# The router's shares spread over partitions by masked products on TensorE instead of DMA transfers, in an eight-core fusion encoder

## The chip, the cores and the metric

The kernel runs on all eight cores of one Trainium2 chip. Each core does four of the 32 images, with the same program and without exchange. The time is device time in microseconds of the slowest core; the span of a core is what lies between its first and its last instruction.

## What is computed

Patches of 8 by 8 pixels are embedded to 64 features, 32 text tokens are put behind them (816 tokens per image), then come one attention layer of one head and one mixture of experts, both with a layer norm ahead and a residual.

```python
h = tok(x, W, b)                                  # 784 tokens of 64 features
h = concatenate([h, txt], axis=1)                 # 816 tokens
h = h + attn(layernorm(h), Wq, bq, Wk, bk, Wv, bv)

def ffn(features):                                # h = h + ffn(layernorm(h))
    rh = relu(features @ router_w1 + router_b1)
    expert_logits = softmax(rh @ router_w2 + router_b2)
    top_w, top_i = top_k(expert_logits, 2)        # 2 of 6 experts
    routing_weights = softmax(top_w)
    h1 = relu(einsum('bsd,edh->bseh', features, expert_w1) + expert_b1)
    h2 = relu(einsum('bseh,ehf->bsef', h1, expert_w2) + expert_b2)
    expert_out = einsum('bsef,efo->bseo', h2, expert_w3) + expert_b3
    return sum(take(expert_out, top_i) * routing_weights)
```

All six experts are computed for all tokens; their second layer's output is multiplied by the token's share of that expert (zero for four of six).

## The kernel before

A token is at home in one of 102 rows, in one of 8 groups (4 tiles `t` by 2 halves `h`). For the products an image is turned: 64 features by two halves fill the 128 partitions, and 408 tokens (half an image) stand along the free side. The stages of an image `b`, by the names in the code: `embed`, `total1`/`subtract1`/`square1`/`variance1`/`root1`/`norm1` (layer norm), `norm1_turned`, `query`, `scores` with `row_maximum` on VectorE (seven tiles of 128 queries by 816 keys), `diagonal` and `shift` (the maxima put onto the queries' columns), `scores_t`, `exps`, `attend`, `attn`, then `total2` to `norm2`, `norm2_turned`, `router`, `logits`, the routing, and for each of three pairs `q` of experts `hidden1`, `hidden2`, `scale_pair`, `expert_out`; last `moe`, `back`, `add_moe` and `store`.

Each engine goes through a list of calls written out by hand (`scores(1, 3)`, `attend(0, 2)`, ...), in order, and waits at a call until its inputs are there. The four images are interleaved in these lists. A second table, `BANK_USES`, says which of the eight PSUM banks each result of TensorE takes and in which order; a product waits until the bank's last reader is done.

The routing (`route(b, k)`, 21 steps on VectorE on tiles of 102 by 48 or less, with two exponentials on ScalarE between) ends in `wts`, 102 rows by 6 experts by 8 groups. How `wts` reaches `scale_pair` is what the change is about. Before: `weights_turned` turns it on TensorE to 48 rows by 102 columns, `weights_copy` puts it into `shares_t`, and `send_shares` on SyncE's queue writes it to DRAM (`share_rows`), waits until it has landed, and reads it back six times, each time with every row broadcast to 64 partitions (`spread`, 128 by 816 floats for each pair). `scale_pair` (line 1606) multiplies each of two experts' 128 by 408 results by it. `expert_bias` adds the third layer's biases, weighted by the same shares, with 8 small products per image (line 931).

## Time and profile before

| | us |
|---|---|
| time, median of 3 runs (lowest, highest) | 146.62 (146.2, 153.85) |
| the profiled execution: its time | 145.94 |
| its span (slowest core, core 3) | 143.9 |
| spans of the eight cores | 137.5 to 143.9 |
| TensorE busy | 124.1 (86%) |
| VectorE busy | 88.3 (61%) |
| ScalarE busy | 61.8 (43%) |
| GpSimd busy | 55.9 (39%) |
| 24 transfers `spread<-share_rows`, 204 KB each | 4.4 median from issue to landing |

The profiled execution took 2.04 us more than the span of its slowest core. TensorE's busy time counts each matmul from start to end, though they overlap, so a stretch in which it is full is one without waits and not one at its peak.

### The profile page before, as it was taken

To read this page: it belongs to the slowest core of one execution; us is meant where nothing else is said; L and a number is where in the kernel's file an instruction comes from. 1 tells how busy PE (TensorE), PEld (TensorE's weight loads), DVE (VectorE), ACT (ScalarE), POOL (GpSimd) and SP (SyncE) were. 2 spreads that over 40 slices of the span, in tenths; PEclk is the share of its full clock that TensorE was granted. 3 is DMA by queue.
4 is the path that set the end of the run, shared out by engine and by line. 5 is a ranking of instruction groups with operands and counts; after the bars stand their busy time and mean duration, and the time that the engine had idled before them with its cause. 6 is when DMAs were issued, how large, how long until landed. Compare 5 with 4: busy or idle time off the path is not lost.

```text
span 143.9 us, 2442 instructions; the slowest of 8 cores (137.5 to 143.9 us)
## 1 busy us (share of the span) xinstructions
PE 124.1 (86%) x833; PEld 64.9 (45%) x833; DVE 88.3 (61%) x197; ACT 61.8 (43%) x112; POOL 55.9 (39%) x72
## 2 busy tenths in 40 slices
PE   6589659999999969999999998997996998995740
PEld 2469335444338424465434664454641473442120
DVE  0642466703874057765795899629987896934650
ACT  3303802458317935149803667643734466001010
POOL 8039596694277993739064230900310000000000
PEclk9965955559999999999999999999999999999686
DMA  5861303101012002200000000028477029388202
GB/s 125 148 228 35 81 11 72 34 5 23 6 29 60 5 0 58 58 2 0 7 0 0 0 0 5 0 45 225 94 172 177 3 41 250 72 189 194 86 21 95
DMA packets 11551, 9.55 MB, mean 66 GB/s; under 512 B 7542, under 2 KB 10167, under 8 KB 11536
## 3 DMA queue, kind: packets, MB, share of 16 engines
q1 hardware_dynamic: 11244, 9.17, 26.7%
q10 hardware_dynamic: 296, 0.23, 0.6%
q8 instruction: 7, 0.11, 0.4%
q14 instruction: 4, 0.03, 0.1%
HBM read 7.65 MB, written 1.75 MB: 65 GB/s over the span
## 4 chain that ended last, share of the span: by engine, by line
PE 46%; DMA 18%; DVE 13%; SPq 7%; issue 5%; ACT 4%; POOL 3%; DVEq 0%; POOLq 0%
PE work L845 12%; PE work L832 10%; DMA share_rows<-shares_t 8%; PE work L812 7%; DMA spread<-share_rows 6%; SPq L540 6%; DMA patches<-in_patches 4%; PE work L777 4%; PE work L787 2%; DVE minus_max L1473 2%; PE work L943 2%; ACT probs L1224 2%; PE work L822 2%; DVE scaled L1606 2%; PE work L858 1%
## 5 line engine op out<-in xcount | busy, mean ns | idle before, releaser
L1473 DVE TENSOR_REDUCE minus_max<-work 128x1 f32<-128x816 f32 (+1 forms) x28 | 27.5, 1002 | 13.4 <-PE work L812 13.3
L1224 ACT ACTIVATE probs<-work 128x816 f32<-128x816 f32 (+1 forms) x28 | 22.5, 853 | 10.5 <-PE work L832 10.4
L582 POOL TENSOR_TENSOR rstd<-var,minus_half 102x8 f32<-102x8 f32 (+1 forms) x9 | 13.6, 1514 | 29.1 <-DVE var L1450 29.1
L832 PE MATMUL work<-shifted,x 64*128 64x408 f32 x112 | 24.6, 561 | 0.3 <-ACT probs L1224 0.2
L845 PE MATMUL work<-probs,keys 128*64 128x408 f32 x112 | 21.8, 516 | 0.5 <-ACT probs L1224 0.5
L1606 DVE SCALAR_TENSOR_TENSOR scaled<-work,minus_b,spread 128x408 f32<-128x408 f32 x24 | 14.2, 637 | 6.2 <-issue 4.4
L812 PE MATMUL work<-x_hi,query_hi 64*128 64x408 f32 x56 | 12.8, 491 | 3.2 <-DVE minus_max L1473 1.4
L832 PEld LDWEIGHTS work<-shifted,x 64*128 64x128 f32 x112 | 11.4, 200 | 7.7 <-issue 3.3
L1287 ACT ACTIVATE act<-work 128x816 f32<-128x816 f32 x12 | 10.0, 848 | 9.6 <-PE work L907 9.6
L907 PE MATMUL work<-x,expert_w 64*64 64x408 f32 x96 | 10.7, 515 | 2.2 <-DVE scaled L1606 1.3
L943 PE MATMUL work<-scaled,late 64*64 64x408 f32 x48 | 11.5, 563 | 1.0 <-DVE scaled L1606 1.0
L845 PEld LDWEIGHTS work<-probs,keys 128*64 128x64 f32 x112 | 7.3, 136 | 10.1 <-issue 9.8
L812 PEld LDWEIGHTS work<-x_hi,query_hi 64*128 64x128 f32 x56 | 5.7, 210 | 13.2 <-issue 11.8
L943 PE MATMUL work<-scaled,other 64*64 64x408 f32 x48 | 11.5, 563 | 0.0
L572 POOL TENSOR_TENSOR max_diag<-early,minus_max 128x512 fp32r<-128x512 f32 (+2 forms) x12 | 7.7, 638 | 9.6 <-DVE minus_max L1473 8.6
L919 PE MATMUL work<-act,late 64*64 64x408 f32 x96 | 10.7, 512 | 0.0
L1417 DVE TENSOR_REDUCE total<-h 102x8 f32<-102x512 f32 (+1 forms) x9 | 5.5, 620 | 5.9 <-POOL h L484 5.9
L777 PE MATMUL work<-embed_w,patches 128*98 128x128 f32 x32 | 7.2, 406 | 1.7 <-DMA patches<-in_patches 1.7
L461 POOL TENSOR_TENSOR xn<-xc,rstd 102x512 f32<-102x512 f32 x7 | 8.3, 1189 | 0.3
L1197 ACT ACTIVATE x<-work 128x408 f32<-128x408 f32 x8 | 4.0, 510 | 10.1 <-PE work L787 10.1
L1280 ACT ACTIVATE patches<-work 128x408 f32<-128x408 f32 x4 | 2.0, 504 | 14.0 <-PE work L943 14.0
L777 PEld LDWEIGHTS work<-embed_w,patches 128*98 128x98 f32 x32 | 6.3, 266 | 2.9 <-issue 2.2
(113 smaller groups left out, 178.8 us busy)
## 6 DMA issues: line engine op xcount, KB each, us to landing
spread<-share_rows SPq DMA_DIRECT2D x24, 204.0 KB, 4.4
key_rows<-xn SPq DMA_DIRECT2D x8, 102.0 KB
out<-h SPq DMA_DIRECT2D x4, 204.0 KB
keys<-key_rows SPq DMA_DIRECT2D x4, 192.0 KB, 2.4
late<-in_late SPq DMA_DIRECT2D x1, 409.5 KB, 7.0
patches<-in_patches SPq DMA_DIRECT2D x1, 392.0 KB, 6.1
patches<-in_patches SPq DMA_DIRECT2D x2, 98.0 KB, 2.5
patches<-in_patches SPq DMA_DIRECT2D x1, 196.0 KB, 5.4
```

The lines of the kernel that those rows point to most:

```text
L582: pool.tensor_tensor(into, values, tokens_of(minus_half[:, :], b, k, p), ALU.pow).then_inc(rstd_ready[k][b], 1)
L777: mm = pe.matmul(bank(u)[0:SEEN, i * P:(i + 1) * P], patches[:, b, t * SEEN:(t + 1) * SEEN], embed_w[:, :], start=True, stop=True)
L812: mm = pe.matmul(bank(u, h)[:, 0:HALF], query_hi[rows, b % 2, t * P:(t + 1) * P], side(x1_hi[rows, b % 2, :], h), start=True, stop=True)
L832: mm = pe.matmul(bank(u, k)[:, 0:HALF], x1[rows, b % RING, t * P:(t + 1) * P], side(shifted[rows, b % 2, :], h), start=True, stop=True)
L845: mm = pe.matmul(part(u)[rows], keys[:, b % RING, t, :], side(probs[:, b % 2, t, :], h), start=(t == 0), stop=(t == NT - 1))
L907: mm = pe.matmul(bank(u, h)[HALVES[j], 0:HALF], expert_w[rows, e * D:(e + 1) * D], x2[rows, b % RING, :], start=True, stop=True)
L919: mm = pe.matmul(bank(u, j)[HALVES[c], 0:HALF], w2[rows, q, HALVES[j]], act1[rows, b % 2, q, c ^ j, :], start=True, stop=True)
L943: mm = pe.matmul(bank(u, c)[HALVES[c ^ j], 0:HALF], out_w[rows, q, :], scaled[rows, 2 * q + j, :], start=(c == 1 and q == 0), stop=(q == P ...
L1224: act.activation(into, pair(u)[0:rows], ACT.Exp, scale=SCALE).then_inc(read[u.bank], 1)
L1287: act.activation(act1[:, b % 2, q, :, :], pair(u), ACT.Relu).then_inc(read[u.bank], 1)
L1473: dve.tensor_reduce(minus_max[0:n, b, t:t + 1], pair(u)[0:n], AX.XY, ALU.max, negate=True).then_inc(read[u.bank], 1)
L1606: last = dve.scalar_tensor_tensor(out=scaled[:, e, :], in0=bank(u, j)[:, 0:HALF], scalar=minus_b2[:, q, j:j + 1], in1=spread[:, b % 2, q, ...
```

## The change

- `send_shares`, its 28 transfers (4 to DRAM, 24 back) and the DRAM tensor go. The last routing step is followed by a split of `wts` into a part rounded to fp32r and the rest (`wts_parts`, columns 0 to 47 and 64 to 111), and `weights_turned` turns both at once (112 rows). `masked_shares` on VectorE writes `shares_t` as 112 by 408: the turned shares repeated for the four tiles, and zero where a row belongs to another tile. `spread_shares(b, q)` on TensorE multiplies that by a matrix of zeros and ones, `pick_w`, two fp32r products of 112 rows by 128 by 408 for each pair, and `spread_copy(b, q)` on ScalarE copies the 128 by 816 result to `spread`. `weights_copy` goes.
- `expert_bias` becomes two fp32r products of 408 columns instead of 8 of 102.
- `pick_w` and `bias_w` are made once: `mark_experts` on VectorE, `mark_rows`, `pick` and a longer `mask_bias` on GpSimd, and four small loads on SyncE's queue ahead of `turn_keys(0)`.
- The routing has 20 steps on other intermediate values, with waits on the step that a step needs instead of on the one before; with the split it issues 21 instructions as before. The two exponentials come after steps 7 and 13 instead of 9 and 14.
- Three idle products more (`WAKING` 6 instead of 5, and two `wake` calls ahead of `query(0)`).
- `diagonal` works on four groups of tiles instead of three.
- `scaled`, `xc1` and `xn1` share one buffer, so the first `scale_pair` also waits for the last use of `xn1`.
- A new order of the calls on every engine, and a new bank plan with 12 more uses of two banks.

The core of the diff:

```diff
+PAIRED = D + SHARES
...
-WAKING = 5
-MAX_TILES = (range(0, 4), range(4, 6), range(6, NT))
+WAKING = 6
+MAX_TILES = (range(0, 2), range(2, 4), range(4, 6), range(6, NT))
...
+            sp.wait_ge(rows_zeroed, 2)
+            for at in (0, D):
+                rows = slice(at, at + SHARES)
+                sp.dma_start(row_mask[rows, :], late_in[0:SHARES, columns(LATE, "mask")]).then_inc(rows_loaded, 16)
+                sp.dma_start(raw_b3[rows, :], late_in[0:SHARES, columns(LATE, "b3")]).then_inc(rows_loaded, 16)
...
-            def send_shares(b):
-
-                k = b % 2
-                wait_read(sp, use(b, "weights"))
-                if b >= 2:
-
-                    for q in range(PAIRS):
-                        sp.wait_ge(spread_loaded[k][q], 32 * (b // 2))
-                sp.dma_start(share_rows[k].rearrange("e (g r) -> (e g) r", g=G), shares_t[:, k, :]
-                             ).then_inc(shares_stored, 16)
-                sp.wait_ge(shares_stored, 16 * (b + 1))
-                if b >= 2:
-                    for q in range(PAIRS):
-                        wait_read(sp, use(b - 2, "hidden2", q))
-                by_pair = share_rows[k].rearrange("(q j) (h n) -> q (j h) n", j=2, h=2)
-                for q in range(PAIRS):
-                    for rows, blocks in ((HALVES[0], slice(0, 4, 3)), (HALVES[1], slice(1, 3))):
-                        sp.dma_start(spread[rows, k, q, :, :],
-                                     by_pair[q, blocks, :].unsqueeze(0).broadcast_to([D, 2, HALF])
-                                     ).then_inc(spread_loaded[k][q], 16)
-
...
+            def pick(b, j):
+
+                pool.wait_ge(experts_marked, 3)
+                pool.wait_ge(rows_marked, TT)
+                shape = [P, PAIRS, D]
+                experts = row_of_expert[:, :].rearrange("p (q j) -> p q j", j=2)[:, :, j]
+                for c in range(2):
+                    pool.tensor_tensor(pick_w[:, :, j, c, :], experts.unsqueeze(2).broadcast_to(shape),
+                                       row_of_half[:, c ^ j:(c ^ j) + 1].unsqueeze(2).broadcast_to(shape), ALU.mult
+                                       ).then_inc(pick_made, 1)
...
             def mask_bias(b):
 
+                pool.wait_ge(bias_summed, 1)
                 wait_read(pool, use(b, "bias"))
-                shape = [SHARES, G, D]
-                pool.tensor_tensor(b3[:, :, :], bias_sum[:, :].unsqueeze(1).broadcast_to(shape),
-                                   mask[0:SHARES].unsqueeze(2).broadcast_to(shape), ALU.mult).then_inc(bias_made, 1)
+                pool.wait_ge(rows_marked, TT)
+                shape = [P, 2, D]
+                pool.tensor_tensor(masked_bias[:, :, :], bias_sum[:, :].unsqueeze(1).broadcast_to(shape),
+                                   row_of_half[:, :].unsqueeze(2).broadcast_to(shape), ALU.mult).then_inc(bias_made, 1)
+                pool.wait_ge(bias_made, 1)
+                pool.tensor_copy(bias_w[:, 0], masked_bias[:, :, :]).then_inc(bias_made, 1)
+                pool.wait_ge(bias_made, 2)
+                pool.tensor_tensor(bias_w[:, 1], masked_bias[:, :, :], bias_w[:, 0].bitcast(F32), ALU.subtract
+                                   ).then_inc(bias_made, 1)
 
...
-                pe.transpose(bank(u)[0:SHARES, 0:ROWS], wts[:, :, :, :].rearrange("p e h t -> p (e h t)"),
+                pe.transpose(bank(u)[0:PAIRED, 0:ROWS],
+                             wts_parts[:, :, :].rearrange("p k s -> p (k s)")[:, 0:PAIRED].bitcast(F32),
                              ident[0:ROWS, 0:ROWS]).then_inc(filled, 1)
+
+            def spread_shares(b, q):
+
+                wait_read(pe, use(b, "weights"))
+                if b == 0:
+                    pe.wait_ge(pick_made, 4)
+                u = take(b, "spread", q)
+                for j in range(2):
+                    mm = pe.matmul(bank(u, j)[:, 0:HALF], pick_w[0:PAIRED, q, j].rearrange("p c f -> p (c f)"),
+                                   shares_t[0:PAIRED, b % 2].rearrange("p t r -> p (t r)"), start=True, stop=True)
+                mm.then_inc(filled, 1)
 
...
-                    pe.wait_ge(bias_made, 1)
+                    pe.wait_ge(bias_made, 3)
                 u = take(b, "moe")
-                for t in range(TT):
-                    for c, rows in enumerate(HALVES):
-                        pe.matmul(bank(u)[rows, t * ROWS:(t + 1) * ROWS], b3[:, 2 * t + c, :],
-                                  shares_t[:, b % 2, :], start=(t == 0), stop=False)
+                for k in range(2):
+                    pe.matmul(bank(u)[:, 0:HALF], bias_w[0:PAIRED, k].rearrange("p c o -> p (c o)"),
+                              shares_t[0:PAIRED, b % 2].rearrange("p t r -> p (t r)"), start=(k == 0), stop=False)
...
-            def weights_copy(b):
-                u = use(b, "weights")
+            def spread_copy(b, q):
+                u = use(b, "spread", q)
                 wait_filled(act, u)
                 if b >= 2:
-
-                    act.wait_ge(shares_stored, 16 * (b - 1))
-                    act.wait_ge(pairs_done, PAIRS * (b - 2) + 1)
-                act.activation(shares_t[:, b % 2, :], bank(u)[0:SHARES, 0:ROWS], ACT.Copy).then_inc(read[u.bank], 1)
+                    wait_read(act, use(b - 2, "hidden2", q))
+                act.activation(spread[:, b % 2, q, :, :], pair(u), ACT.Copy).then_inc(read[u.bank], 1)
 
...
+                    after(18)
                     if b >= 1:
                         wait_filled(dve, use(b - 1, "weights"))
-                    by_row = [wsum[:, n, :, :].rearrange("p (t h) e -> p e h t", h=2) for n in range(2)]
-                    done = dve.tensor_tensor(wts[:, :, :, :], by_row[0], by_row[1], ALU.add)
+                    mixed_by_expert, share_by_expert = (x.rearrange("p (t h) e -> p e h t", h=2) for x in (
+                        mixed[:, :, :], wide(first_share[:, :], E_)))
+                    done = dve.tensor_tensor(wts[:, :, :, :], mixed_by_expert, share_by_expert, ALU.mult)
+                else:
+                    after(19)
+                    flat = wts[:, :, :, :].rearrange("p e h t -> p (e h t)")
+                    hi, lo = (wts_parts[:, i, 0:SHARES] for i in range(2))
+                    if b == 0:
+                        dve.wait_ge(rows_zeroed, 4)
+                    dve.tensor_copy(hi, flat).then_inc(wts_rounded, 1)
+                    dve.wait_ge(wts_rounded, b + 1)
+                    done = dve.tensor_tensor(lo, flat, hi.bitcast(F32), ALU.subtract)
                 done.then_inc(route_step, 1)
+
+            def masked_shares(b):
+
+                u = use(b, "weights")
+                wait_filled(dve, u)
+                dve.wait_ge(rows_marked, TT)
+                if b >= 2:
+                    wait_filled(dve, use(b - 2, "spread", PAIRS - 1))
+                    dve.wait_ge(pairs_done, PAIRS * (b - 2) + 1)
+                shape = [PAIRED, TT, ROWS]
+                dve.tensor_tensor(shares_t[0:PAIRED, b % 2], bank(u)[0:PAIRED, 0:ROWS].unsqueeze(1).broadcast_to(shape),
+                                  row_of_tile[0:PAIRED].unsqueeze(2).broadcast_to(shape), ALU.mult
+                                  ).then_inc(read[u.bank], 1)
 
             def routes(b, steps):
                 for k in steps:
...
-                dve.wait_ge(spread_loaded[b % 2][q], 32 * (b // 2 + 1))
+                    wait_filled(dve, use(IMAGES - 1, "norm1", 0))
+                    wait_filled(dve, use(IMAGES - 1, "norm1", 1))
+                    dve.wait_ge(keys_stored, 32 * IMAGES)
+                wait_read(dve, use(b, "spread", q))
```

The new order shows at three places. First TensorE at the start. Before, all four images are embedded (L777) before the first image's normed tokens are turned (L787) and its queries made (L799):

```order
L777 MATMUL work<-embed_w,patches 98x128 x4
L754 MATMUL work<-first_pack,query_pack 128x320
L745 MATMUL work<-turned_w 128x128
L777 MATMUL work<-embed_w,patches 98x128 x8
L787 MATMUL work<-early,xn 128x102 x8
L799 MATMUL work<-x,score_w 128x408 x2
L812 MATMUL work<-x_hi,query_hi 128x408 x8
L787 MATMUL work<-early,xn 128x102 x4
```

In the changed kernel the same place reads so (L833 embeds, L843 turns, L855 makes queries, L868 scores, L786 is an idle product, L816 prepares the experts' first layer):

```order
L833 MATMUL work<-embed_w,patches 98x128 x4
L809 MATMUL work<-first_pack,query_pack 128x320
L800 MATMUL work<-turned_w 128x128
L816 MATMUL work<-first_pack,query_pack 128x384
L843 MATMUL work<-early,first_rows 128x102 x8
L786 MATMUL work<-idle_w 128x512 x2
L855 MATMUL work<-x,score_w 128x408 x2
L833 MATMUL work<-embed_w,patches 98x128 x4
L868 MATMUL work<-x_hi,query_hi 128x408 x4
L833 MATMUL work<-embed_w,patches 98x128 x4
```

The embedding of images 2 and 3 has moved behind the first queries and the first scores.

Second, TensorE at the end, from the turn of the last image's shares on. Before (L895 is that turn, L907 `hidden1`, L952 `back`, L919 `hidden2`, L931 `expert_bias`, L943 `expert_out`):

```order
L895 MATMUL work<-early,wts 48x102
L907 MATMUL work<-x,expert_w 64x408 x4
L952 MATMUL work<-early,patches 102x128 x8
L919 MATMUL work<-act,late 64x408 x4
L931 MATMUL work<-shares_t,b 64x102 x8
L919 MATMUL work<-act,late 64x408 x4
```

In the changed kernel (L951 is that turn, L987 `hidden2`, L1010 `expert_out`, L975 `hidden1`, L962 `spread_shares`, L998 `expert_bias`):

```order
L951 MATMUL work<-early,wts_parts 112x102
L987 MATMUL work<-act,late 64x408 x4
L1010 MATMUL work<-first_rows,late 64x408
...
L975 MATMUL work<-x,expert_w 64x408 x4
...
L962 MATMUL work<-shares_t,pick_w 128x408 x4
L987 MATMUL work<-act,late 64x408 x8
L962 MATMUL work<-shares_t,pick_w 128x408 x2
L998 MATMUL work<-shares_t,bias_w 128x408 x2
L987 MATMUL work<-act,late 64x408 x4
```

Less work of image 2 stands behind the turn than before (one `hidden2` instead of three), and the six spread products of image 3 have come in.

Third, VectorE's last calls. Before (L1588 writes `wts` of image 3, L1614 is `moe`, L1620 `add_moe`, L1606 `scale_pair`):

```order
L1588 TENSOR_TENSOR wts<-wsum 102x48
L1614 TENSOR_TENSOR patches<-work,patches 128x408 x2
L1620 TENSOR_TENSOR h<-work,h 102x512 x2
L1606 SCALAR_TENSOR_TENSOR scaled<-work,minus_b,spread 128x408 x12
L1614 TENSOR_TENSOR patches<-work,patches 128x408 x2
```

In the changed kernel (L1697 and L1699 split the shares, L1711 is `masked_shares`, L1747 `add_moe`, L1733 `scale_pair`, L1741 `moe`):

```order
L1690 TENSOR_TENSOR wts<-mixed,first_share 102x48
L1697 CAST wts_parts<-wts 102x48
L1699 TENSOR_TENSOR wts_parts<-wts,wts_parts 102x48
L1711 TENSOR_TENSOR shares_t<-work,row_of_tile 112x408
L1747 TENSOR_TENSOR h<-work,h 102x512
L1733 SCALAR_TENSOR_TENSOR first_rows<-work,minus_b,spread 128x408 x2
L1741 TENSOR_TENSOR patches<-work,patches 128x408
L1733 SCALAR_TENSOR_TENSOR first_rows<-work,minus_b,spread 128x408 x6
```

Eight of the 24 scalings stand behind the last image's shares instead of twelve.

## Rows read from the trace of the kernel before

**Rows 1.** The page: busy time, share of the span and instructions of each engine.

```profile
PE 124.1 (86%) x833; PEld 64.9 (45%) x833; DVE 88.3 (61%) x197; ACT 61.8 (43%) x112; POOL 55.9 (39%) x72
```

**Rows 2.** The chain that ended last, its end: start us, us, what.

```profile
119.88 0.28 PE work L895
...
120.46 4.59 DMA share_rows<-shares_t
...
128.26 5.48 DMA spread<-share_rows
...
134.02 2.78 PE work L943 x16
...
138.69 0.69 DVE h L1620
```

**Rows 3.** Timeline of VectorE: the last row maximum of image 3.

```profile
79.60 0.95 DVE L1473 TENSOR_REDUCE minus_max<-work 48x1 f32<-48x816 f32 x1
```

**Rows 4.** The cores' spans and mean granted clocks: the slowest and the fastest.

```profile
core 3: 143.9 us, clock 0.907
core 7: 137.5 us, clock 0.956
```

**Rows 5.** Busy time in stretches of core 3; the granted clock stands behind POOL.

```profile
25.00:30.00 5.00, 4.99 (x14) 2.12 (x12) 2.61 (x3) 2.38 (x5) 3.43 (x7) 0.50 0.16 35
120.00:145.00 25.00, 15.62 (x153) 6.95 (x152) 11.61 (x20) 2.51 (x5) 0.00 (x0) 0.85 0.46 116
```

**Rows 6.** Groups of instructions: busy us, mean ns | idle before, releaser.

```profile
L1606 DVE SCALAR_TENSOR_TENSOR scaled<-work,minus_b,spread 128x408 f32<-128x408 f32 x24 | 14.2, 637 | 6.2 <-issue 4.4 <-PE work L919 1.5
L1224 ACT ACTIVATE probs<-work 128x816 f32<-128x816 f32 (+1 forms) x28 | 22.5, 853 | 10.5 <-PE work L832 10.4
L1496 DVE SCALAR_TENSOR_TENSOR routed<-work,routed 64x408 fp32r<-64x408 f32 x4 | 2.3, 586 | 4.1 <-ACT routed L1248 4.1
L822 PEld LDWEIGHTS work<-max_diag,all_ones 128*128 128x128 f32 x8 | 1.7, 213 | 2.7 <-issue 2.1 <-POOL max_diag L572 0.5
```

**Rows 7.** Timeline of VectorE and GpSimd: a routing step alone, one beside GpSimd.

```profile
114.11 0.21 DVE L1519 TENSOR_TENSOR tie<-lg,best 102x48 f32<-102x48 f32 x1
114.35 0.21 DVE L1522 TENSOR_TENSOR tie<-tie,late 102x48 f32<-102x48 f32 x1
...
83.82 1.25 DVE L1588 TENSOR_TENSOR wts<-wsum 102x48 f32<-102x48 f32 x1
...
83.70 1.27 POOL L484 TENSOR_TENSOR h<-xc,h 102x512 f32<-102x512 f32 x1 [2.81 <-DVE xc L1487]
```

**Rows 8.** The same chain earlier: TensorE's pieces in dense stretches.

```profile
25.14 0.64 PE work L822
...
63.56 0.69 PE work L877 x2
64.24 0.19 PE work L822
...
89.38 2.96 PE work L845 x16
```

**Rows 9.** Timeline of TensorE: two `hidden1`, then `hidden2`; a wait for GpSimd.

```profile
52.64 0.64 PE L812 MATMUL work<-x_hi,query_hi 64*128 64x408 f32 x4 [0.61 <-POOL x_hi L479]
...
98.67 1.60 PE L907 MATMUL work<-x,expert_w 64*64 64x408 f32 x16 [0.63 <-DVE xc L1487]
100.06 0.89 PE L919 MATMUL work<-act,late 64*64 64x408 f32 x8
```

**Rows 10.** Timeline of all engines at the start: start us, us, engine, line.

```profile
10.02 0.41 DVE L1450 TENSOR_REDUCE var<-sq 102x4 f32<-102x260 f32 x1
...
11.09 3.73 PE L777 MATMUL work<-embed_w,patches 128*98 128x128 f32 x16
...
11.60 1.55 POOL L461 TENSOR_TENSOR xn<-xc,rstd 102x512 f32<-102x512 f32 x1
...
14.62 0.99 PE L787 MATMUL work<-early,xn 102*128 102x102 f32 x8
```

More of the change, by code:

```diff
@@ new lines @@
+    (1, ("blend",), 2, 1),
+    (2, ("scores", 0), 3, 2),
+    (2, ("scores", 1), 6, 2),
+    (2, ("scores", 2), 3, 2),
+    (2, ("scores", 3), 6, 2),
+    (2, ("scores", 4), 4, 2),
+    (2, ("scores", 5), 6, 2),
+    (0, ("norm2",), 3, 1),
+    (3, ("norm1", 0), 2, 1),
+    (2, ("scores", 6), 4, 2),
+    (0, ("router",), 3, 1),
+    (2, ("shift", 0), 0, 1),
+    (3, ("norm1", 1), 6, 1),
+    (1, ("attn",), 4, 2),
+    (2, ("shift", 1), 1, 1),
+    (0, ("logits",), 2, 1),
+    (0, ("hidden1", 0), 6, 2),
@@ L201 @@
+    (3, ("shift", 0), 6, 1),
+    (1, ("norm2",), 2, 1),
+    (2, ("attn",), 3, 2),
+    (3, ("shift", 1), 7, 1),
+    (1, ("router",), 2, 1),
+    (3, ("scores_t", 0), 0, 2),
+    (3, ("scores_t", 1), 6, 2),
+    (3, ("scores_t", 2), 4, 2),
+    (3, ("scores_t", 3), 2, 2),
+    (3, ("scores_t", 4), 0, 2),
+    (3, ("scores_t", 5), 6, 2),
+    (0, ("weights",), 4, 1),
+    (3, ("scores_t", 6), 2, 2),
+    (0, ("spread", 0), 0, 2),
+    (1, ("logits",), 4, 1),
     (0, ("hidden1", 1), 6, 2),
-    (0, ("hidden1", 2), 3, 2),
+    (0, ("hidden1", 2), 2, 2),
@@ L220 @@
-    (1, ("moe",), 6, 2),
-    (3, ("hidden1", 0), 4, 2),
-    (3, ("hidden1", 1), 2, 2),
-    (3, ("weights",), 4, 1),
-    (3, ("hidden1", 2), 0, 2),
-    (0, ("back",), 5, 1),
-    (1, ("back",), 3, 1),
-    (2, ("hidden2", 0), 0, 2),
+    (0, ("hidden2", 1), 4, 2),
+    (0, ("spread", 1), 2, 2),
+    (2, ("norm2",), 7, 1),
+    (3, ("blend",), 6, 1),
+    (2, ("router",), 7, 1),
+    (1, ("weights",), 4, 1),
+    (3, ("attn",), 0, 2),
+    (1, ("hidden1", 0), 2, 2),
+    (2, ("logits",), 5, 1),
@@ new lines @@
+    (0, ("spread", 2), 0, 2),
+    (1, ("spread", 0), 6, 2),
+    (0, ("moe",), 2, 2),
+    (0, ("hidden2", 2), 0, 2),
+    (1, ("hidden1", 1), 6, 2),
+    (1, ("hidden2", 0), 4, 2),
+    (1, ("hidden1", 2), 6, 2),
+    (3, ("norm2",), 0, 1),
+    (1, ("spread", 1), 6, 2),
+    (3, ("router",), 4, 1),
+    (1, ("spread", 2), 0, 2),
+    (2, ("hidden1", 0), 6, 2),
+    (1, ("hidden2", 1), 2, 2),
+    (3, ("logits",), 1, 1),
+    (2, ("weights",), 0, 1),
+    (2, ("hidden1", 1), 4, 2),
+    (2, ("hidden1", 2), 2, 2),
@@ L234 @@
-    (3, ("moe",), 2, 2),
-    (2, ("back",), 7, 1),
-    (3, ("back",), 1, 1),
+    (3, ("hidden1", 2), 6, 2),
+    (3, ("spread", 0), 0, 2),
+    (3, ("spread", 1), 2, 2),
+    (3, ("hidden2", 0), 6, 2),
+    (3, ("hidden2", 1), 4, 2),
+    (3, ("spread", 2), 2, 2),
+    (3, ("moe",), 0, 2),
+    (3, ("hidden2", 2), 6, 2),
+    (1, ("back",), 5, 1),
+    (2, ("back",), 4, 1),
+    (3, ("back",), 6, 1),
 )
@@ L1051, in _ @@
             attend(2, 4)
[L1052 to L1056 removed]
             scores(3, 5)
             scores(3, 6)
+            attend(2, 5)
+            attend(2, 6)
+            shift(3, 0)
             norm2_turned(1)
[L1060 to L1061 removed]
+            attn(2)
+            shift(3, 1)
             router(1)
[L1063 to L1066 removed]
             scores_t(3, 0)
```

720 lines of the change are left out of this document (375 added, 345 removed).

## Prediction

> **What bounds the kernel now.** I read the page first: TensorE is busy 86% of the span, VectorE 61% [rows 1]. Then the chain that ended last, from its end backwards. Three marks divide the span of the slowest core, core 3. T is the end of the last row maximum of image 3, 80.55 us [rows 3]. W is the start of the last turn of the shares on TensorE, 119.88 [rows 2]. The end is 143.9 [rows 4].
>
> From W to the end, 24.0 us, the chain is a string of transfers: the shares go to DRAM (4.59), come back by six transfers one behind another, the last of them seen to land 5.48 after its issue, and only then do the last scaling and the last `expert_out` run [rows 2]. In that stretch TensorE is busy 15.6 of 25 us, VectorE 11.6 [rows 5]. So this stage is bound by transfers.
>
> From T to W (39.3 us) it is otherwise. I count what VectorE must do there in its list, at the rows' prices: a small routing step takes 0.21 and follows the one before after 0.24 [rows 7]; a scaling of a pair is two instructions of 0.64, 1.2 with what overlaps [rows 6]; an operation over about 400 to 512 columns is 0.6, as `routed` at 0.586 [rows 6]. Sum: 33.9 (worked out below). The rest, 5.4, is waiting for TensorE, GpSimd and ScalarE in turn. Neither engine alone is the bound; both are nearly full.
>
> Before T, TensorE is nearly always full, but at the start partly at half clock, 1.2 GHz: from 25 to 30 us it is busy all the time at a granted 0.50 [rows 5]. The fastest core ends 6.4 us ahead of the slowest, with a higher mean clock [rows 4].
>
> **The change part by part.**
>
> *From W to the end.* All transfers between the last shares and the last scaling go. What comes instead: the turn 0.28 [rows 2], `masked_shares` 0.6 (112 by 408 out of PSUM, nearest to `routed` [rows 6]). Meanwhile TensorE works through its list: one `hidden2`, three `expert_out`, one `hidden1`. Two `hidden1` take 1.39 from the start of the first to the start of what follows (98.67 to 100.06 [rows 9]), so 0.7 each, and I use 0.7 for `hidden2` and `expert_out` too, which issue as many columns: 5 x 0.7 = 3.5. Then two spreads of image 3. A full-height fp32r product of 408 columns is 0.19 in a dense stretch [rows 8], two make a spread: 0.38, so 0.8 for both. Two `hidden2` 1.4: 5.7 after W, with the first of them ready at about 5.0. ScalarE's copy of 816 columns is 0.85 [rows 6] and lies beside this. VectorE scales three pairs, 3.6, from 5.1 to 8.7. The last `expert_out` 0.7, ScalarE's copy 0.5, `moe` 0.6, the last `back` 0.6, `add_moe` 0.7 [rows 2]: W + 12.0 with small latencies. The last add now ends at 139.38 [rows 2] and the span 4.5 later, with the store; that stays. W to end: 16.5 instead of 24.0, a gain of 7.5.
>
> *From T to W.* Here work is pulled forward and added. VectorE, changed kernel: 71 small routing instructions (8 of image 0, 21 each of three images; the routing has one step less, the split adds one instruction, so their number stays) 17.0; six logit reads 1.4; eight pairs scaled 9.6; two `attn_rows` 1.7; thirteen operations of 0.6, 7.8; three `masked_shares` 1.8. Sum 39.3. Before it is the same without the three masks (1.8), with two pairs (2.4) and two `moe` (1.2) less: 33.9. TensorE, changed kernel: seven units of `scores_t` and nine of `attend` at 0.74 (four units 2.96 [rows 8]) 11.8; ten `hidden1`, eight `hidden2`, six `expert_out` at 0.7, 16.8; three `router` at 0.69 [rows 8] 2.1; nine spreads and three bias sums at 0.38, 4.6; small ones (turns, `attn`, `logits`, `back`), thirteen at up to 0.5, as the turn of half an image at the start [rows 10], about 5. Sum 40.3, of which the last scores stand about 1 before T: 39.3. Both engines thus need the whole of what the stretch takes now, and they wait for each other: VectorE for the turn of the shares (in TensorE's list behind the sixth `scores_t`), TensorE's `logits(3)` and its last turn for VectorE. Before, the waits were 5.4; I take 5. T to W: 44.3 instead of 39.3, a loss of 5.0.
>
> *The start.* TensorE embeds images 2 and 3 from 11.09, and only at 14.62 turns image 0, whose normed rows were ready at 13.15 [rows 10]. Those in turn came late because the second variance (10.02 [rows 10]) stood behind the bias of image 1. In the new order variance and both embeddings step aside, and `prepare_expert` (about 1.2 at half clock) comes in: the turn can start near 12.4, 2.2 earlier. The embedding of image 2, 1.9 at half clock (half of 3.73 [rows 10]), now stands between the queries and the first scores, where TensorE waits for ScalarE's copy (0.85 [rows 6]) and the latencies around it anyway: some 0.7 back. Gain 1.5, between 0 and 2.5, since on other cores the transfers of the patches land at other times. The idle products lie in the wait for the copies of image 0: nothing, or 0.4 each at half clock if the copies come sooner. The four small loads are issued before the keys of image 0 are normed; their cover gone, keys would come late, but they are first wanted far later.
>
> *The middle.* Moved in ahead of T: the embedding of image 3 (0.9) and one `hidden1` (0.7), out: one `attend` (0.7). Loss 0.9. The new order on GpSimd puts `round1(2)` and the keys of image 1 sooner, for which TensorE waits at 52.64 and just after [rows 9]: gain 1.2. A denser start should shorten the half-clock stretch: all of it gone would give back half of some 7 us of dense work, 3.7; I take 1.5. Net gain 1.8. GpSimd's new pieces (four marks, four `pick`, three of `mask_bias` for one of 512 columns) are small and have its idle time as cover. One of them can hold up VectorE, however: `wts` took 1.25 beside GpSimd's residual, against some 0.24 [rows 7]. I put no more than 1 on this, both ways.
>
> The Trainium skill (SBUF — State Buffer, "SBUF: two separate sides") states that VectorE and GpSimd share one pair of ports as an exclusive lock, taken also by a VectorE operation with two SBUF inputs; the row of 1.25 agrees with it. By that rule a masking that reads PSUM and one SBUF tile is not held up, while routing steps are, once each.
>
> Sum: 7.5 - 5.0 + 1.5 + 1.8 = 5.8 less: 143.9 - 5.8 = 138.1 of span, and with the 2.04 between span and time 140.1. I say 140.0. The profiled execution (145.94) lies 0.7 under the median of the runs.
>
> **The rivals.**
>
> *B, the start does more.* Clock high through the whole of the start (2.2 more) and waits from T to W of 2 instead of 5, since none hangs on a transfer any more: 134.8. For it: core 7 has the same work and loses less to the clock [rows 4]. Against: the row maxima still pace the first scores at 1 us each, so TensorE is again idle in between. Chance 0.2.
>
> *C, what is gained behind W is given back before it.* Twelve copies of 0.85 (10.2 us, [rows 6]) enter ScalarE's list ahead of `relu1`s and exponentials, and VectorE's list alternates routing and scaling, so it waits for either. With waits of 9 instead of 5 and no gain at the start: 145.5, within 2%. Chance 0.2.
>
> *D, the full-height products cost more than 0.19.* If a weight load (0.213 [rows 6]) is not covered by the product before it, each takes 0.40; 32 of them (24 spreads, 8 biases) add 6.7: 146.7, no change. Against it, the product of 0.19 stands between two other full-height ones [rows 8], and there is no room in it for a load. Chance 0.04. The Trainium skill (TensorE: Matmul & The Clock Gate, "The mechanism") speaks for this rival: a weight load overlaps a running product when the row groups differ; the piece of 0.19 does not agree.
>
> *E, slower.* TensorE's clock falls to half in the last third, where products and scalings alternate. A full-height product then takes 0.64 [rows 8]: 32 x 0.45 = 14.4 on the path, 154. It turns slower than before by 2% once each costs 0.3 more than 0.19, about 0.5. For it: from 120 on the clock is already 0.85 on average, and the last sixteen pieces of `expert_out` take 2.78 [rows 5, 2]. Against: that is behind waits for transfers, which go. Chance 0.06.
>
> The Trainium skill (same page, "What's actually happening") states that the clock is halved after idleness and restored by steady work; core 3's rows agree in kind. By it the end would run at full clock once the waits are gone, against E.
>
> **How the numbers follow.** Forecast 0.5, B 0.2, C 0.2, D 0.04, E 0.06. A measurement tells about 2% from no change, here 143.7 and 149.6. Faster: 0.5 + 0.2 + 0.07 of C = 0.77; same: 0.13 + 0.04 = 0.17; slower 0.06. The range goes from B's 134.8, a little under, to C's 145.5: 134.5 to 145.5.
>
> **What would show it.** After the last turn of the shares 16 to 17 us remain, not 24, without DMA but the stores. From the last row maximum to that turn 44 us, not 39, with VectorE busy about 39 of them; 40 would speak for B, 48 for C. Spread products 0.38 a pair in a dense stretch. First turn of normed rows (now at 14.62 [rows 10]) near 12.4 where the patches land alike. I am wrong if the stretch before the last turn grows by more than the 7.5, or if the half-clock stretch moves to where work is dense.

## The result, and the profile after

The changed kernel is faster: 0.937 times the kernel before, 95% interval 0.926 to 0.948. Its lowest runs took 136.95 and 137.21 us, the second of them profiled. In some executions, here and in the experiments, two or more cores ran at a mean clock of 0.78 to 0.89 throughout; such cores and the times of such executions enter no comparison below, and e5, which had no other execution, is given no time.

The page after, busy time by engine ([rows 1] before):

```profile
PE 124.9 (92%) x810; PEld 64.2 (47%) x810; DVE 88.2 (65%) x205; ACT 70.3 (52%) x120; POOL 59.0 (44%) x90
```

The cores' spans and clocks, the fastest and the slowest of after ([rows 4] before):

```profile
core 2: 131.4 us, clock 0.990
core 3: 135.4 us, clock 0.977
```

TensorE's busy time hardly changed, 124.9 for 124.1 us; the span around it shrank by 8.5. I use the marks of the prediction and one more: F, the start of the first row maximum. On core 3 of both:

| core 3 | before | predicted | after |
|---|---|---|---|
| start to F | 19.25 | | 18.33 |
| F to T | 61.3 | | 56.9 |
| start to T | 80.55 | 77.25 | 75.2 |
| T to W | 39.3 | 44.3 | 41.7 |
| W to end | 24.0 | 16.5 | 18.45 |
| span | 143.9 | 138.1 | 135.4 |
| time | 145.94 | 140.0 | 137.21 |

Busy time of core 3 after, from F to T, T to W, W to the last add, and to the end; the granted clock stands behind POOL:

```profile
18.30:75.20 56.90, 54.94 (x321) 27.68 (x319) 38.36 (x60) 30.92 (x53) 43.06 (x60) 0.97 0.10 23
75.20:116.95 41.75, 41.15 (x327) 21.23 (x326) 34.11 (x114) 27.53 (x47) 5.87 (x5) 1.00 0.01 1
116.95:130.50 13.55, 12.11 (x110) 5.52 (x108) 8.91 (x15) 4.85 (x7) 0.00 (x0) 1.00 0.11 32
130.50:135.40 4.90, 0.00 (x0) 0.00 (x0) 0.00 (x0) 0.00 (x0) 0.00 (x0) 0.71 0.27 86
```

Read the second row first: from T to W TensorE is busy 41.15 of 41.75 us and VectorE only 34.11. TensorE's list is now the bound from F until a few microseconds ahead of the last add. The chain that ended last shows it behind W ([rows 2] before):

```profile
116.32 0.42 PE work L962 x2
116.74 0.38 PE work L998 x2
117.11 0.09 PE work L951
117.20 0.85 PE work L987 x8
118.05 1.37 PE work L1010 x16
119.42 0.69 PE work L975 x8
120.11 0.69 PE work L1010 x8
120.79 0.93 PE work L962 x4
121.72 1.53 PE work L987 x16
123.25 0.57 PE work L962 x2
123.83 0.37 PE work L998 x2
124.19 0.85 PE work L987 x8
125.04 1.37 PE work L1010 x16
126.41 0.58 PE work L1019 x4
126.99 0.89 PE work L1010 x8
...
127.90 0.52 ACT patches L1359
...
128.44 0.59 DVE patches L1741
...
129.08 0.66 PE work L1019 x4
...
129.77 0.69 DVE h L1747
```

No transfer is in it. L962 are the spread products, L998 the bias sums, L951 the turn, L975 `hidden1`, L987 `hidden2`, L1010 `expert_out`, L1019 `back`. Two spread or bias products directly behind full-height ones take 0.37 to 0.42, for a forecast 0.38; the first two behind products of 64 rows take 0.57. The way back costs as well: eight 64-row products take 0.69 (119.42), but 0.85 directly behind full-height ones (117.20, 124.19).

TensorE at the start on core 3, before, then after (start, duration of a group, how many, idle time ahead of it):

```profile
16.45 0.96 PE L799 MATMUL work<-x,score_w 64*128 64x408 f32 x4 [0.85 <-ACT x L1197]
18.50 1.05 PE L812 MATMUL work<-x_hi,query_hi 64*128 64x408 f32 x4 [1.09 <-issue]
20.40 0.71 PE L812 MATMUL work<-x_hi,query_hi 64*128 64x408 f32 x2 [0.85 <-DVE minus_max L1473]
...
22.82 0.71 PE L812 MATMUL work<-x_hi,query_hi 64*128 64x408 f32 x2
```

```profile
15.07 1.67 PE L855 MATMUL work<-x,score_w 64*128 64x408 f32 x4
16.67 1.12 PE L833 MATMUL work<-embed_w,patches 128*98 128x128 f32 x8
17.84 0.64 PE L868 MATMUL work<-x_hi,query_hi 64*128 64x408 f32 x4
18.41 1.12 PE L833 MATMUL work<-embed_w,patches 128*98 128x128 f32 x8
19.48 0.46 PE L868 MATMUL work<-x_hi,query_hi 64*128 64x408 f32 x2
20.40 0.45 PE L868 MATMUL work<-x_hi,query_hi 64*128 64x408 f32 x2 [0.46 <-DVE minus_max L1573]
```

A pair of score products takes 0.71 before and 0.45 after. Before, TensorE stood still 0.85, 1.09 and 0.85 us in a row around the first scores and then worked at the lower clock (1.2 GHz) until about 31; the last 0.71 pair of image 0 ends at 26.4. After, the embeddings of images 2 and 3 (L833) fill these places, and from 16.67 on the products shown run at 2.4 GHz. Not all that follows does: on cores 1, 3 and 7 of this execution the clock fell once more, for some 3 us behind 23 (granted 0.65 from 24 to 28 on core 3), and from F to T they took 56.9 us, the other five 55.7.

### The profile page after: what moved, and what is told of

Its sections match the earlier page's. It is cut to its first block, busy times and chain, and to the rows that moved or that the text cites. A ratio compares the mean times of both kernels' runs of the same rounds, so it can differ in the third digit from the quotient of the medians.

```text
span 135.4 us, 2422 instructions; the slowest of 8 cores (131.4 to 135.4 us)
## 1 busy us (share of the span) xinstructions
PE 124.9 (92%) x810; PEld 64.2 (47%) x810; DVE 88.2 (65%) x205; ACT 70.3 (52%) x120; POOL 59.0 (44%) x90
## 4 chain that ended last, share of the span: by engine, by line
PE 73%; DVE 10%; ACT 5%; issue 3%; DMA 3%; POOL 0%; SPq 0%; DVEq 0%; ACTq 0%; POOLq 0%
PE work L888 15%; PE work L901 15%; PE work L987 5%; PE work L1010 5%; PE work L868 5%; PE work L975 4%; DVE minus_max L1573 4%; PE work L833 3%; DMA patches<-in_patches 3%; PE work L962 3%; PE work L855 3%; PE work L933 3%; ACT probs L1305 2%; DVE first_rows L1733 2%; PE work L914 2%
## 5 line engine op out<-in xcount | busy, mean ns | idle before, releaser
L888 PE MATMUL work<-shifted,x 64*128 64x408 f32 x112 | 23.3, 536 | 0.9 <-ACT probs L1305 0.7
L1733 DVE SCALAR_TENSOR_TENSOR first_rows<-work,minus_b,spread 128x408 f32<-128x408 f32 x24 | 14.1, 634 | 1.6 <-PE work L987 0.8
L868 PE MATMUL work<-x_hi,query_hi 64*128 64x408 f32 x56 | 12.2, 458 | 0.9 <-DVE minus_max L1573 0.6
L586 POOL TENSOR_TENSOR max_diag<-early,minus_max 128x256 fp32r<-128x256 f32 (+1 forms) x16 | 8.4, 525 | 8.0 <-DVE minus_max L1573 6.1
L1344 ACT ACTIVATE spread<-work 128x816 f32<-128x816 f32 x12 | 9.9, 847 | 1.7 <-PE work L962 1.6
L975 PE MATMUL work<-x,expert_w 64*64 64x408 f32 x96 | 10.3, 515 | 0.2 <-DVE first_rows L1733 0.2
L987 PE MATMUL work<-act,late 64*64 64x408 f32 x96 | 10.2, 509 | 0.0
L1010 PE MATMUL work<-first_rows,late 64*64 64x408 f32 x48 | 10.2, 509 | 0.0
L1010 PE MATMUL work<-first_rows,other 64*64 64x408 f32 x48 | 10.1, 509 | 0.0
L1550 DVE TENSOR_REDUCE var<-sq 102x8 f32<-102x520 f32 (+1 forms) x9 | 5.7, 630 | 6.5 <-ACT sq L1262 6.2
L1312 ACT ACTIVATE blend_t<-work 128x408 f32<-128x408 f32 x4 | 2.0, 512 | 14.2 <-PE work L901 14.2
L868 PEld LDWEIGHTS work<-x_hi,query_hi 64*128 64x128 f32 x56 | 5.3, 185 | 7.9 <-issue 7.0
L495 POOL TENSOR_TENSOR first_rows<-first_rows,rstd 102x512 f32<-102x512 f32 x7 | 7.8, 1118 | 0.3
L962 PE MATMUL work<-shares_t,pick_w 112*128 112x408 f32 x24 | 7.1, 392 | 0.2 <-DVE xc L1587 0.2
```

What stands on the lines that cost most here:

```text
L868: mm = pe.matmul(bank(u, h)[:, 0:HALF], query_hi[rows, b % 2, t * P:(t + 1) * P], side(x1_hi[rows, b % 2, :], h), start=True, stop=True)
L888: mm = pe.matmul(bank(u, k)[:, 0:HALF], x1[rows, b % RING, t * P:(t + 1) * P], side(shifted[rows, b % 2, :], h), start=True, stop=True)
L962: mm = pe.matmul(bank(u, j)[:, 0:HALF], pick_w[0:PAIRED, q, j].rearrange("p c f -> p (c f)"), shares_t[0:PAIRED, b % 2].rearrange("p t r - ...
L975: mm = pe.matmul(bank(u, h)[HALVES[j], 0:HALF], expert_w[rows, e * D:(e + 1) * D], x2[rows, b % RING, :], start=True, stop=True)
L987: mm = pe.matmul(bank(u, j)[HALVES[c], 0:HALF], w2[rows, q, HALVES[j]], act1[rows, b % 2, q, c ^ j, :], start=True, stop=True)
L1010: mm = pe.matmul(bank(u, c)[HALVES[c ^ j], 0:HALF], out_w[rows, q, :], scaled[rows, 2 * q + j, :], start=(c == 1 and q == 0), stop=(q == P ...
```

## The experiments

Each row gives medians over the cores of the profiled execution, in the marks above (for e9 and e11 over cores 0 to 3). The times are the lowest of each kernel's runs, mostly of a single execution; the kernel before had between 145.9 and 147.9 as its lowest beside them, and differences under 1 us say little.

| kernel | F | F–T | T–W | W–end | lowest time |
|---|---|---|---|---|---|
| before | 18.5 | 61.1 | 39.0 | 22.8 | 145.9 to 147.9 |
| changed | 17.7 | 55.7 | 41.7 | 18.5 | 136.95 |
| changed, again (a0) | 18.5 | 55.7 | 41.7 | 18.6 | 138.01 |
| e1 no idle products | 19.4 | 56.0 | 41.8 | 18.6 | 137.7 |
| e2 embeddings first | 19.9 | 57.9 | 41.7 | 18.5 | 142.09 |
| e3 transfers | 18.5 | 55.7 | 47.2 | 20.9 | 145.63 |
| e4 before, idle products | 17.8 | 61.2 | 39.1 | 24.1 | 145.88 |
| e5 spread twice | 17.6 | 55.7 | 44.4 | 19.6 | |
| e6 chained routing waits | 16.9 | 55.7 | 42.3 | 18.5 | 138.01 |
| e7 before, four groups | 18.9 | 60.6 | 39.4 | 24.5 | 147.24 |
| e8 e2 with idle in the gaps | 18.5 | 56.2 | 41.8 | 18.7 | 140.07 |
| e9 before, embeddings later | 19.7 | 71.6 | 39.8 | 23.4 | 158.6 |
| e10 idle while loading | 15.7 | 56.2 | 41.7 | 18.5 | 136.49 |
| e11 before, idle in the gaps | 19.1 | 59.3 | 39.5 | 26.0 | 147.7 |

F moves with the arrival of the patches, by 2 to 6 us between the cores of one execution. T–W and W–end vary little between the cores of a kernel that has no transfer of shares (41.7 to 41.8 and 18.5 to 18.9 after). Where it has them W–end varies more: 22.8, 24.1 and 24.5 in before, e4 and e7, whose edits leave the end alone.

### Transfers or order: e3

The changed kernel's lists, routing and start, with the shares sent by transfers again.

```diff
-            spread_shares(0, 0)
...
-                act.activation(spread[:, b % 2, q, :, :], pair(u), ACT.Copy).then_inc(read[u.bank], 1)
+            send_shares(0)
+            send_shares(1)
+            send_shares(2)
+            send_shares(3)
```

> The new order, routing and start, but the shares again spread by transfers as before (no masked shares, no spread products or copies, the old small bias products). Theory A (the transfers cost what stands behind the last turn of the shares): from that turn to the end about 24 us instead of 18.5, the stretch ahead of it 39.5 instead of 42, time 140 to 142. Theory B (the order alone would have hidden them): time 137 within 1, and the stretch behind the last turn near 18.

Measured 0.979 (0.961 to 0.998) of the kernel before, lowest 145.63. Beside it the changed kernel took 138.01 and the one before 147.94: of 9.9 us, 7.6 are lost again. By the marks 5.4 of them lie ahead of W and 2.4 behind it. Waits of core 5 from T to W: engine, line, what for, total, times, longest.

```profile
DVE first_rows L1701 <- DMA spread<-share_rows: 7.7, 2, 4.3
```

Theory A holds in that the transfers cost what the order alone would not have hidden, but its places were wrong: it had 5.5 us behind W, where 2.4 were found, and a shorter stretch ahead of W, which grew by 5.5 instead. In this order VectorE waits for them already there, 3.4 to 7.7 us on the eight cores. The order does not hide the transfers, it relies on their absence.

### What a spread costs: e5

```diff
-                for j in range(2):
+                for j in (0, 1, 0, 1):
                     mm = pe.matmul(bank(u, j)[:, 0:HALF], pick_w[0:PAIRED, q, j]
```

> The changed kernel with each spread product issued twice into the same bank: 24 more full-height products of 408 columns, 18 of them before W, 6 behind. Theory P: at 0.19 us each in sequence, T to W grows from 41.8 by 3.4 to 45.2, W to end from 18.5 by 1.1 to 19.6, in all 4.6. If each costs 0.40, as rival D of the prediction had it, 7.2 and 2.4, in all 9.6. Rival V (VectorE and ScalarE pace T to W, and TensorE has room): T to W grows by less than 1.

T to W grew by 2.6, for 3.4 expected, and W to end by 1.1: 0.18 each for the 6 behind W, and 0.15 each for the 18 ahead of it, where TensorE's 0.6 us of idle time took up some. From T to W on core 3, but for its last 0.05 us:

```profile
72.60:116.90 44.30, 44.15 (x345) 24.68 (x344) 33.72 (x113) 27.57 (x47) 5.86 (x5) 1.00 0.00 1
```

TensorE is the bound there: added work lengthens the stretch, and VectorE's busy time does not grow (33.7, for 34.1 in the changed kernel). Rival V falls, rival D's 0.40 too. What remains of D is the entry of 0.19, as long as one weight load (187 ns as the median, line L962), when 64-row products stand ahead; the chain above shows it at 123.25, and 0.17 of it at 120.79. The return of 0.16 to 64-row products comes on top. The Trainium skill (TensorE: Matmul & The Clock Gate, "The mechanism") states that weight loads are pulled ahead when the row groups don't conflict, or when the load goes to the background weight buffer. Behind 64-row products a full-height load shows as 0.19, as the first condition has it; behind full-height ones, where the row groups conflict too, it does not show, so the row groups alone do not decide here.

### The routing's waits: e6

```diff
                 def after(step):
-                    dve.wait_ge(route_step, ROUTE * b + 1 + step)
+                    dve.wait_ge(route_step, ROUTE * b + k)
```

> The changed kernel with each routing step on VectorE waiting for the one right before it, as the kernel before had it. Theory P: nothing, as TensorE has other work in its list all through T to W: 41.8 stays within 0.2, W to end 18.5 stays. Rival V (VectorE is as nearly full as forecast): three images' routings of some 20 steps at about 0.05 more each, T to W grows by 2 to 3.

T to W 42.3 instead of 41.7, on all cores alike, the rest unchanged. Between the two expectations, nearer to P: the looser waits are worth 0.6 us.

### The start: e1, e4, e2, e8, e7

e1 takes the three idle products out of the changed kernel, e4 puts them into the one before.

> The changed kernel without its three added idle products, all else the same. Theory 1 (the idle products keep TensorE's clock up through the first scores): most cores again show 7 to 13 us at half clock between 15 and 32 us, the last row maximum of image 3 comes 1.5 to 3 us later, time 138.5 to 140. Theory 2 (the new order fills TensorE's waits, and the idle products do nothing): no more cores at half clock than in the changed kernel, time 137 within 0.5.

> The kernel before with the three early idle products of the changed one, and nothing else. Theory P (from first row maximum to end the list of TensorE paces the changed kernel, and the order at the start, not the idle products, took the half-clock stretch away): no change, first row maximum to T stays near 61 us (median over the cores) and the low slices between 15 and 32 us stay. Rival K (the idle products keep the clock high): the low slices go, first row maximum to T falls by 2 to 4 us.

e1, on four cores: F 19.4 for 17.7 and 18.5, and F to T 56.0 for 55.7. The stretch at half clock behind F does not come back, against theory 1. But in e1's core 3 the embedding of image 2 still runs at the lower clock, where it took 1.12 above:

```profile
16.86 2.02 PE L831 MATMUL work<-embed_w,patches 128*98 128x128 f32 x8
```

The next two groups, scores and an embedding, take 1.05 and 1.49 for 0.64 and 1.12. So the idle products bring the rise of the clock forward, by up to 1.7 us of work on this core; the lowest times (137.7, 138.01) don't tell the kernels apart. In the kernel before no gain shows (0.999, 0.985 to 1.013; F to T 61.2 for 61.1), presumably because the gaps behind them undo it.

e2 puts the embeddings of images 2 and 3, with their copies, back ahead of the first turn; e8 fills the places that they left with four idle products each.

```diff
+            embed(2, 0)
+            embed(3, 0)
             norm1_turned(0, 0)
...
             query(0)
-            embed(2, 0)
+            wake(0, 2)
             scores(0, 0)
             scores(0, 1)
-            embed(3, 0)
+            wake(0, 3)
```

(The two `wake` lines, four products each, are in e8 only.)

> The changed kernel with the embedding of images 2 and 3 put back ahead of the first turn of normed rows on TensorE, and their copies back ahead of the first copies on ScalarE. Theory 2 (the order at the start gives the gain before the first row maximum and keeps TensorE dense behind it): the first row maximum comes 1 to 2.5 us later and the half-clock stretch returns, time 138.5 to 140.5. Theory 1 (the clock is held by the idle products alone): the row maximum 1 us later at most, no half clock behind it, time 137 to 138.

> The kernel of e2_embeds_first (changed kernel, embeddings of images 2 and 3 back ahead of the first turn) with four idle products of 512 columns in each of the two places that the embeddings left: behind the queries of image 0 and behind its second scores. It shows whether those places count for the work in them or for TensorE not standing still. Theory G (the two gaps let the clock fall to 1.2 GHz just where work becomes dense): the pairs of score products behind the first row maxima take 0.45 again instead of 0.71, first row maximum to T falls from 58.0 to 55 to 56 (55.7 of the changed kernel less the embedding of image 3, plus idle products), time 2 us under e2's 142.1. Rival S (the place of the work matters: order and banks): 0.71 stays, first row maximum to T stays at 58.

e2's core 3, then e8's:

```profile
19.25 0.63 PE L868 MATMUL work<-x_hi,query_hi 64*128 64x408 f32 x4 [1.17 <-ACT query_hi L1286]
20.90 0.45 PE L868 MATMUL work<-x_hi,query_hi 64*128 64x408 f32 x2 [1.01 <-DVE minus_max L1573]
21.82 0.71 PE L868 MATMUL work<-x_hi,query_hi 64*128 64x408 f32 x2 [0.46 <-DVE minus_max L1573]
```

```profile
17.52 0.45 PE L872 MATMUL work<-x_hi,query_hi 64*128 64x408 f32 x2
18.43 0.46 PE L872 MATMUL work<-x_hi,query_hi 64*128 64x408 f32 x2 [0.46 <-DVE minus_max L1579]
```

With the places empty the clock falls on all eight cores of e2, and F to T is 57.9. With idle products in them it stays up to 30 us on all eight of e8 and F to T is 56.2; the time, of one execution each, is 2.0 us less. Theory G: TensorE must be kept moving there, with what does not matter much. The Trainium skill (same page, "What's actually happening") states that the clock is throttled after idleness and released by activity; the two traces agree in kind.

e7 gives the kernel before the four groups of maxima.

> The kernel before with the row maxima marked in four groups (2, 2, 2 and the rest) instead of three (4, 2 and the rest), and nothing else. Theory P (the scores that follow the first row maxima start sooner, TensorE is idle less and the half-clock stretch is shorter): first row maximum to T falls by 1 to 2.5 us from 61.2. Rival N (TensorE's order places the marked scores only behind all row maxima of an image, so an earlier mark is not used): no change.

1.005 (0.994 to 1.016), F to T 60.6 for 61.1: 0.5 of the 5.4 at most, less than the cores of the kernel before differ among themselves (59.6 to 62.0).

### The start in the kernel before: e9, e11

e9 moves the two embeddings in the kernel before; e11 moves nothing and puts four idle products into each of the two places.

```diff
             query(0)
+            wake(0, 2)
             scores(0, 0)
             scores(0, 1)
+            wake(0, 3)
```

> The kernel before with one part of the change alone: the embeddings of images 2 and 3 put behind the queries and the second scores of image 0, with their copies and statistics behind those of image 0; shares still by transfers. Theory G: first turn of normed rows about 1.5 us earlier where the patches land late, the pairs of score products 0.45 instead of 0.71, first row maximum to T from 61.2 to 58 (2 to 3 of the 5.5 that the changed kernel gained there, plus one embedding moved in), T to W 39 and W to end 23 as before; time 3 to 4 us under the kernel before, 0.975 of it. Rival S: no more than 1 us.

> The kernel before with four idle products of 512 columns behind the queries of image 0 and four behind its second scores, nothing moved: the places that in the changed kernel the embeddings of images 2 and 3 fill. It prices the clock alone in the kernel before. Theory G: the pairs of score products behind the first row maxima take 0.45 instead of 0.71, first row maximum to T falls from 61.2 to 58.5 (2.3 is what the half-rate stretch cost between e2 and the changed kernel, where one embedding moved the other way; e8 gave back 1.8), T to W and W to end stay at 39 and 23: time about 0.98 of the kernel before. Rival S (in the kernel before the first row maxima pace TensorE there, and the clock costs nothing): 0.45 shows in the products, but first row maximum to T falls by less than 1.

e9 says nothing of the clock's price. TensorE waited long in the middle (core 3: total, times, longest), presumably because the later statistics of image 2 hit GpSimd's list, which I had not fitted. It took 1.084 (1.073 to 1.094).

```profile
PE work L799 <- ACT probs L1224: 5.2, 1, 5.2
PE work L845 <- POOL keys L633: 3.9, 1, 3.9
```

e11 does: the pairs take 0.45, F to T falls by 1.8 to 59.3, and yet the time is no better (147.7 against 146.7). W to end grew by 3, from 22.8 to 26.0. The chain of e11's core 1, SPq being SyncE's queue of issues:

```profile
111.99 3.62 DMA share_rows<-shares_t
...
115.63 0.60 SPq L542
...
118.82 0.59 SPq L542
...
119.57 4.61 DMA share_rows<-shares_t
```

Here the last image's shares were turned at 117.6, but their store could only be issued behind the six broadcasts of image 2, at 119.5; in [rows 2] it followed the turn after 0.58. The broadcasts were late because image 2's own store took 3.62. It took 3.3 to 3.7 on all eight cores of e11, and 1.5 to 1.9 on every core of before, e4 and e7; the edit changes nothing there. Why it took longer is open; e11 ran on another chip than the other experiments and was profiled once. So e11 shows the price of the clock from F to T, and that its gain was lost in the string of transfers in this execution; that it always would be is not shown. In the changed kernel a gain at the start does reach the end: between e2 and e8 T–W and W–end stay within 0.2.

### A version that starts sooner: e10

One more idle product at the very start, one behind each of the first two embeddings, two behind `prepare_turned`.

> The changed kernel with five more idle products of 512 columns between the first loads' arrivals: one more at the very start, one behind each of the first two embeddings, two behind the turned weights. On cores whose patches land late the products from 7.5 to 16 us ran at half rate (first turn of image 0 1.57 for 8). Theory G: with TensorE never still, they run at full rate on most cores (0.54 for 4), the first scores come at 15 to 16.5 on every core instead of 15 to 18.8, and the time falls by 1.5 to 2 us, 1 to 1.5%. Rival L (the arrival of the patches sets the start, and idle products at half clock, 0.43 each, delay it): first scores as before or 0.5 later, time the same.

The first scores came at 15.2 to 15.3 on five cores and at 16.3, 16.5 and 17.5 on three, where the changed kernel had 15.05 to 18.2. F to T is 0.5 longer (1.2 to 1.3 on cores 4, 6 and 7, where the clock fell for some 3 us behind 20 to 22). The slowest core's span is 134.6 for 135.4 and 136.1 in the two profiles of the changed kernel, the time 136.49 for 136.95, 137.21 and 138.01. That is the expected direction, 0.5 to 1.5 us, from one execution: the best time measured, not a proven gain. The changed kernel run again gave the spread between executions:

> The changed kernel again, beside the others on one chip. Both theories expect a time near 137 us and 0.937 of the time before; from the last row maximum of image 3 to the last turn of the shares about 42 us, and from there to the end about 18.5.

## Why the prediction was right, and where its steps were not

**Faster, by the mechanism named.** 137 us lies in the range, 3 below the forecast of 140. The main step, transfers out and TensorE and VectorE in their place, holds: e3 puts them back and loses 7.6 us. The sizes of the steps were less good, and that they add up to within 3 us is in part luck: a start and middle that gave 2.0 more than forecast, a loss that was 2.6 smaller, and an end that gave 1.95 less.

**W to end: 16.5 predicted, 18.45 measured.** The terms of single pieces were right (0.69 for eight 64-row products, 0.38 for a spread). Wrong was the bound: I let VectorE's scalings set the pace, from 5.1 to 8.7 behind W. TensorE sets it. Its list reaches the last `expert_out` at W + 10.0 (126.99). At the forecast's own prices that list alone is about 9.3 long: ten groups at 0.7, three spreads and the bias sums at 0.38, the turn (0.25) and a `back` (0.58); the other 0.7 are the entries of 0.19 and returns of 0.16. That is 1.3 of the 1.95. The pieces behind it took 3.5 for 3.3, the store 4.9 for 4.5.

**T to W: a loss of 5.0 predicted, 2.4 measured.** I added VectorE's new work, 5.4, to waits that I left nearly as they were. But VectorE is not the bound of this stretch. Core 3 before, from T to W (after: the second of the four rows above):

```profile
80.55:119.88 39.33, 36.28 (x319) 19.30 (x318) 31.68 (x106) 22.47 (x44) 6.85 (x6) 1.00 0.33 78
```

TensorE's busy time rose from 36.3 to 41.15, by 4.9, and its idle time fell from 3.05 to 0.6: that is the 2.4. VectorE was idle 7.6 us both before and after, so the waits that the forecast took as 5 did not fall at all; it had read them off a sum for VectorE that was too high, 33.9 for 31.7 busy before and 39.3 for 34.1 after. The 71 routing steps, put at 17.0, are busy for 13.8 (15.0 in e6, where each waits for the one before), and they overlap with the rest. TensorE's sum was nearer, 39.3 for 41.15, but I had made none for the kernel before and did not let it decide. Rival B had the stretch at 41.3 because no wait hangs on a transfer any more. Its length came close; its reason is not shown. Before, no core waited more than 1.4 us for a transfer from T to W; the 3.4 to 7.7 us in e3 belong to the new order.

**Start and middle: 3.3 predicted together, 5.3 measured.** On core 3 the start gave 0.9 for 1.5, the middle 4.4 for 1.8. I gave the half-clock stretch 1.5 of a possible 3.7. It went altogether on five of the eight cores. Its price is 1.7 us by e2 against e8, 1.8 by before against e11, so the 1.5 was near and the 3.7 of rival B too high, perhaps because the row maxima hold TensorE up there anyway. TensorE's waits from 33 us to T fell from 2.1 to 0.6 (medians over the cores), for a forecast 1.2 from GpSimd. What the forecast lacks is a further fall of TensorE's busy time: from F to T it went from 57.3 to 53.6, by 3.7, and the clock accounts for 1.8. Four groups of maxima bring 0.5 at most; the remainder lies in the new order and bank plan and was not divided further. The first turn was put at 12.4; it came at 12.7 on core 3 (14.62 in [rows 10]), but took 1.57 at the lower clock, so F gained 0.9.

**The idle products** were costed at nothing to a loss; e1, with F 0.9 to 1.7 later, speaks for a gain of about 1 us where cores start late.

**The rivals.** C (given back before W by ScalarE's copies) did not happen: VectorE waited for a spread copy 0.7 in all (first row; groups of instructions of core 3: busy, mean ns, idle before).

```profile
L1733 DVE SCALAR_TENSOR_TENSOR first_rows<-work,minus_b,spread 128x408 f32<-128x408 f32 x24 | 14.1, 634 | 1.6 <-PE work L987 0.8 <-ACT spread L1344 0.7
...
L1711 DVE TENSOR_TENSOR shares_t<-work,row_of_tile 112x408 fp32r<-112x408 f32 x4 | 2.3, 582 | 2.8 <-PE work L951 2.8
```

D happened only at entries and returns, E not at all: the granted clock was 1.00 from T to the last add. The masking (second row) took 0.58 for a forecast 0.6, while one routing step took 1.08 instead of 0.21 beside a GpSimd operation of 1.04 (rows below). The Trainium skill (SBUF — State Buffer, "SBUF: two separate sides") has the two engines share a pair of ports as a lock, for operations with two SBUF inputs; the routing step agrees. On the masking the trace says nothing: no GpSimd operation ran beside any of the four.

```profile
85.33 1.08 DVE L1639 TENSOR_TENSOR chosen<-first_key,top_key 102x48 f32<-102x48 f32 x1
```

```profile
85.30 1.04 POOL L504 TENSOR_TENSOR xn<-xc,rstd 102x512 f32<-102x512 f32 x1
```

## What to carry to other kernels

Where two engines are both nearly full, sum both of them for the kernel before as well and see which one's idle time can still fall: here VectorE's stayed at 7.6 us, TensorE's fell from 3.05 to 0.6, and the length of the stretch followed TensorE. A gain made ahead of a chain of transfers need not reach the end (e11), so try an edit at the start together with the removal of what stands behind it. And look at TensorE's waits just ahead of dense work: products put there, even idle ones, paid for themselves in e8.

## What was not expected of the hardware

The granted clock in the records was no guide to the start. On core 4 of the changed kernel it reads 1.00 from 10 to 16 us, while eight turns take 1.57 (0.87 on cores at the full clock, as in e8's core 3) and the idle products behind them 1.06 for two (0.60 in e8):

```profile
10.00:16.00 6.00, 6.00 (x19) 3.23 (x18) 1.77 (x4) 3.06 (x9) 2.62 (x3) 1.00 0.33 77
```

```profile
12.21 1.57 PE L843 MATMUL work<-early,first_rows 102*128 102x102 f32 x8
13.57 1.06 PE L786 MATMUL work<-idle_w 128*128 128x512 bf16 x2
```

Durations of equal products are the safer sign. And no long silence preceded the fall: on core 3 of e2 TensorE waited 1.17, 1.01 and 0.46 us with products between, and in the same places of e8, where the clock stayed up, 0.20 and 0.46.
